# A transformer block on one core: block order in G0 and H0, bank order in U, and a bound on the weights checked one layer later

## The chip, the cores and the metric

One core of a Trainium2 chip runs the whole program. The metric is the device time of one execution in microseconds (us); lower is better. The kernel before takes 2025.21 us, the median of three runs (2024.83 to 2025.28).

## What is computed

Sixteen tiles of 512 tokens by 256 features go through two layers, all in float32: a linear attention with 16 heads and a gated feed-forward net with ternary weights, then a softmax attention over the 512 tokens of a tile and three chained linear maps with a tanh. Each of the four is added to its input, after a layer norm.

```python
x = x + _L0_attn_ref(_layernorm(x), ...)   # phi(q), phi(k) = silu + 1; kv = phi(k)^T v; out = phi(q) kv
x = x + _L0_ffn_ref(_layernorm(x), ...)
x = x + _L1_attn_ref(_layernorm(x), ...)   # softmax
x = x + _L1_ffn_ref(_layernorm(x), ...)

def _L0_ffn_ref(x, w1_w, w1_s, w2_w, w2_s, h1_w, h1_s, h2_w, h2_s, w3_w, w3_s):
    h = silu(_tlin(x, w1_w, w1_s)) * _tlin(x, w2_w, w2_s)      # 256 -> 1024
    h = gelu(_tlin(h, h1_w, h1_s), approximate=False)          # 1024 -> 1024
    h = gelu(_tlin(h, h2_w, h2_s), approximate=False)          # 1024 -> 1024
    return _tlin(h, w3_w, w3_s)                                # 1024 -> 256
    # _tlin(x, w, s) = einsum('bsi,oi->bso', x, w) * s, the entries of w are -1, 0 or 1
```

## The kernel before

The feed-forward net, called B, works on halves of a tile (256 tokens), features on the partitions. Its steps are U0 to U3 (w1 and w2, silu and product), G0 to G3 (h1, gelu), H0 to H3 (h2, gelu) and W (w3). Each U, G or H step makes 256 of the 1024 hidden features, in two output halves of 128. A letter and colon ahead of a step names its stage: a and p are the linear attention of a coming tile, c and d the softmax attention and end of an earlier tile, f, m and n small preparations.

Every activation is kept twice: a high half in 16 bits (`act_hi`; `last_hi` for what H makes) and the rest, the low half, in 32 bits (`act_lo`). Since ternary weights fit 16 bits exactly, a G or H step (`hidden`, L1164 to L1184) is two passes over the eight blocks of 128 input features: a high pass with weights read as 16-bit, and a low pass with 32-bit weights. Each block takes two matmuls, one for each output half. Steps with an even number run the high pass first, those with an odd number the low pass (L1126), so that neighbouring steps meet in the same kind. All 32 matmuls add into one PSUM bank. A U step (L1208 to L1229) does the same over two blocks for w1 and w2, which have a bank each (`n` = 0 and 1): the high pass over both banks, then the low pass over both, or the other way round.

G0 and H0 are the first steps to read what U or G made, so they alone wait, block pair by block pair: the high pass on `hi_ready`, the low pass on `ffn_ready` (L1172 to L1175). The last pair, blocks 6 and 7, is made by U3 or G3, which run directly ahead on TensorE (PE). For U3: ACT's silu on bank 0 (L1010), DVE's product with bank 1 (L818), DVE's copy to 16 bits (L822, the high half), POOL's difference (L673, the low half). For G3: two gelus and the copy on ACT (L1016, L1020), the difference on DVE (L826).

Every engine has an order of its steps written out by hand, for FIRST (the start, the first tile), BODY (14 rounds) and END. A round of BODY has both halves of a tile. In `PE_ORDERS` a step can be cut in two: `H0a` is its first pass and `H0b` its second, with other steps between. In the body's first half G0 is in one piece and H0 is cut: `... c:CS3 H0a c:CO1 c:CP2 H0b c:CO2 c:CP3 H1 ...`. In the second half both are cut: `G0a c:CFb G0b ... G3 a:AKV0 a:AKV1 a:AKV2 a:AKV3 H0a a:AS a:AQ a:AM H0b H1a a:AO ...`. There ACT runs G3 behind the four AKV steps. AKV makes phi(k) and v, AS kv, AQ phi(q), AM kv times the output weights, AO the output; CS, CP and CO are the scores, the transposed probabilities and the product with the values.

That the weights fit 16 bits is checked while they are there for the first time, in FIRST. Weights pass through a scratch tensor in DRAM and land in SBUF. A LOOK takes 2048 words of each partition: ACT squares and sums the low 16 bits of the first 1024, DVE takes the maximum of those of the other 1024 (L958). BOUND0 (w1, w2, two looks) and BOUND1 (h1, four looks) take the maximum of the high 16 bits of all words on DVE (L965) and compare it, and that of the scales, with limits. CHECK0 to CHECK3, one for each layer, add up the counts over the partitions on PE (L1386 to L1390) and let the flag decide which form of the layer's steps runs. DVE's order has LOOK00, LOOK01 and BOUND0 ahead of CHECK0, and LOOK10 to LOOK13 and BOUND1 ahead of a:AQ and CHECK1.

Of the kernel before, what the change touches and what calls it, by code (L numbers as in the profile page):

```python
# [311 lines left out]
def build(nc, a):  # L312
    with ExitStack() as ctx:
# [215 lines left out]
        def low_halves(j):  # L529

            halves = checked[j // 10].bitcast(U16).rearrange("p (n h) -> p n h", h=2)[:, :, 0]
            piece = halves[:, j % 10 * LOOK:(j % 10 + 1) * LOOK]
            return piece[:, :SQUARED], piece[:, SQUARED:]

        def high_halves(j):

            halves = checked[j // 10].bitcast(BF16).rearrange("p (n h) -> p n h", h=2)[:, :, 1]
            return halves[:, j % 10 * LOOK:(j % 10 + 1) * LOOK]

# [151 lines left out]
        def _(dve):  # L691
# [21 lines left out]
            def part(step, c, slots, share=""):  # L713
# [240 lines left out]
                elif kind == "LOOK":  # L954

                    dve.wait_ge(landed(j), 16)
                    at = LOW_AT[j // 10] + 2 * (j % 10)
                    dve.tensor_reduce(lowsum[:, at:at + 1], low_halves(j)[1], AX.X, ALU.max).then_inc(s["look_max"], 1)  # L958
                elif kind == "BOUND":

                    at = LOW_AT[j] + 2 * LOOKS[j]
                    which = ((0, 1), (2,))[j]
                    for n in range(LOOKS[j]):
                        dve.wait_ge(landed(10 * j + n), 16)
                        dve.tensor_reduce(widest[:, n:n + 1], high_halves(10 * j + n), AX.X, ALU.max, apply_absolute_value=True)  # L965
                    for n, layer in enumerate(which):
                        last = dve.tensor_reduce(widest[:, LOOKS[j] + n:LOOKS[j] + n + 1], scales[:, layer, :], AX.X, ALU.max,
                                                 apply_absolute_value=True)
# [123 lines left out]
        def _(pe):  # L1092
# [71 lines left out]
            def hidden(c, layer, weights, src, j, piece):  # L1164
# [3 lines left out]
                def emit(exact):  # L1168
                    passes = passes_of(j, exact)
                    for which in passes[len(passes) // 2 if piece == "b" else 0:len(passes) // 2 if piece == "a" else None]:  # L1170
                        for k in range(KH):
                            if j == 0 and k % 2 == 0 and which == "hi":  # L1172
                                pe.wait_ge(s["hi_ready"], c.value("hi_ready", k // 2 + 1 - PAIRS))
                            elif j == 0 and k % 2 == 0:
                                pe.wait_ge(s["ffn_ready"], c.value("ffn_ready", k // 2 + 1 - PAIRS))  # L1175
                            for o in range(2):
                                w = weights[:, k, (2 * j + o) * P:(2 * j + o + 1) * P]
                                lhsT, rhs = operands(which, w, act_whole[src][:, k, :], act_hi[src][:, k, :], act_lo[src][:, k, :])
                                last = pe.matmul(two(bank)[:, o, :], lhsT, rhs, start=k == 0 and o == 0 and which == passes[0],  # L1179
                                                 stop=k == KH - 1 and which == passes[-1], skip_group_check=True)  # L1180
# [5 lines left out]
            def part(step, c, slots, piece=""):  # L1186
# [21 lines left out]
                elif kind == "U":  # L1208
                    if j == 0 and piece != "b":
                        wait_half(c)  # L1210
                    def emit(exact):
                        passes, begun_at = passes_of(j, exact), {}
                        for which in passes:
                            for n in halves(piece, 2):
                                if which == passes[0]:
                                    begun_at[n] = to_fill(pe, c, "ffn_fill", n)
                                bank, done = begun_at[n]
                                for o in range(2):
                                    cols_o = slice((2 * j + o) * P, (2 * j + o + 1) * P)
                                    for k in range(KD):  # L1220
                                        lhsT, rhs = operands(which, w12[:, n, k, cols_o], half[:, k, :], half_hi[:, k, :],
                                                             half_lo[:, k, :])
                                        last = pe.matmul(two(bank)[:, o, :], lhsT, rhs,  # L1223
                                                         start=k == 0 and o == 0 and which == passes[0],
                                                         stop=k == KD - 1 and which == passes[-1], skip_group_check=True)
                                if which == passes[-1]:
                                    last.then_inc(done, 1)

# [211 lines left out]
```

## Time and profile before

| | |
|---|---|
| median of three runs | 2025.21 us |
| the profiled execution | 2029.02 us |
| its span, first to last instruction | 2027.2 us |
| mean granted clock of PE | 0.982 of full speed |
| busy: PE, DVE, ACT, POOL | 96%, 64%, 50%, 19% of the span |
| G and H, high pass (L1179) | 4096 matmuls, 274 ns each in the records |
| G and H, low pass (L1179) | 4096 matmuls, 284 ns each in the records |

PE is TensorE, DVE VectorE, ACT ScalarE, POOL GpSimd, SP the engine that issues the DMAs. L12 is line 12 of the kernel before. An idle time in brackets ends with the instruction in whose row it stands, and names what released it. Matmuls overlap, so a row's length is more than the sum of the distances between its matmuls.

### The profile page before, as it was taken

How to read it: one execution, taken by the hardware profiler on the slowest of the kernel's cores; microseconds unless marked ns; L12 is line 12 of the kernel's file. 1: busy time of each engine (PE TensorE's matmuls, PEld its weight loads, DVE VectorE, ACT ScalarE, POOL GpSimd, SP SyncE). 2: the span in 40 equal slices, each digit the busy share in tenths (PEclk: the TensorE clock that was granted, in tenths of full speed). 3: DMA queues.
4: the chain of work that ended last, by engine and by line, in shares of the span. 5: the costliest groups of instructions: out<-in, count | busy, mean ns of one | idle time of the engine just before them, and what ended most of it. 6: DMA issues, size and time to landing. Idle time of an engine off the chain costs nothing.

```text
span 2027.2 us, 37571 instructions
## 1 busy us (share of the span) xinstructions
PE 1949.4 (96%) x15288; PEld 1795.6 (89%) x15288; DVE 1299.5 (64%) x3308; ACT 1023.3 (50%) x1786; POOL 389.4 (19%) x344
## 2 busy tenths in 40 slices
PE   7899999999999999999999999999999999999998
PEld 6798989888998889989889898889988899898987
DVE  6745757566675666756567576666856667566456
ACT  2445445554454555546464455544545555464443
POOL 1111311112111121210213111121111212102121
PEclk8899999999999999999999999999999999999999
DMA  9500000000000000000000000000000000000000
GB/s 376 193 2 1 22 1 1 22 1 22 1 5 18 1 22 1 22 1 1 22 1 22 1 1 22 1 22 1 11 11 1 22 1 12 1 1 11 1 1 22
DMA packets 24531, 45.93 MB, mean 23 GB/s; under 512 B 1264, under 2 KB 21488, under 8 KB 24176
## 3 DMA queue, kind: packets, MB, share of 16 engines
q1 hardware_dynamic: 24352, 43.41, 6.2%
q8 instruction: 129, 2.11, 0.4%
q14 instruction: 50, 0.41, 0.1%
HBM read 35.02 MB, written 19.92 MB: 27 GB/s over the span
## 4 chain that ended last, share of the span: by engine, by line
PE 89%; ACT 6%; DVE 3%; DMA 1%; issue 1%; SPq 0%; DVEq 0%; ACTq 0%
PE ffn_fill L1179 43%; PE att_fill L1099 25%; PE ffn_fill L1223 11%; PE ffn_fill L1244 6%; ACT L1016 2%; PE att_fill L1197 1%; ACT act L1016 1%; PE att_fill L1322 1%; ACT act_hi L1020 1%; DVE act L818 1%; ACT act L1010 1%; DVE widest L965 1%; PE ffn_fill L1099 1%; DMA scratch_w2T<-in_w2T 1%; DMA w<-scratch_w1T 0%
## 5 line engine op out<-in xcount | busy, mean ns | idle before, releaser
L1179 PE MATMUL ffn_fill<-act_hi,h 128*128 128x256 f16 x4096 | 494.6, 274 | 49.1 <-ACT act_hi L1020 39.3
L1179 PE MATMUL ffn_fill<-act_lo,h 128*128 128x256 f32 x4096 | 518.4, 284 | 0.0
L1179 PEld LDWEIGHTS ffn_fill<-act_lo,h 128*128 128x128 f32 x4096 | 496.4, 189 | 2.7
L1179 PEld LDWEIGHTS ffn_fill<-act_hi,h 128*128 128x128 bf16 x4096 | 382.6, 98 | 124.6 <-ACT act_hi L1020 47.9
L1027 ACT ACTIVATE act<-ffn_fill,scales 128x256 f32<-128x256 f32 x256 | 107.4, 471 | 286.2 <-PE ffn_fill L1179 285.9
L673 POOL TENSOR_TENSOR act_lo<-act,act_hi 128x512 fp32r<-128x512 f32 x128 | 150.1, 1173 | 510.6 <-DVE act_hi L822 510.6
L656 POOL TENSOR_TENSOR rstd_B<-var_eps_B,minus_half 128x2 f32<-128x2 f32 x32 | 27.8, 869 | 825.6 <-DVE var_eps_B L704 825.6
L1010 ACT ACTIVATE act<-ffn_fill,scales 128x256 f32<-128x256 f32 x256 | 107.4, 471 | 155.0 <-PE ffn_fill L1223 155.0
L818 DVE SCALAR_TENSOR_TENSOR act<-ffn_fill,scales,act 128x256 f32<-128x256 f32 x256 | 111.9, 478 | 53.5 <-ACT act L1010 49.5
L804 DVE STREAM_TRANSPOSE half<-xn_b 32x128 f32<-32x128 f32 x464 | 140.3, 302 | 6.5
L1223 PE MATMUL ffn_fill<-half_lo,w 128*128 128x256 f32 x1024 | 141.7, 289 | 0.0
L826 DVE TENSOR_TENSOR act_lo<-act,act_hi 128x512 fp32r<-128x512 f32 x128 | 95.3, 744 | 64.0 <-ACT act_hi L1020 63.4
L1223 PE MATMUL ffn_fill<-half_hi,w 128*128 128x256 f16 x1024 | 129.9, 275 | 0.0
L1223 PEld LDWEIGHTS ffn_fill<-half_lo,w 128*128 128x128 f32 x1024 | 127.3, 190 | 0.9
L1016 ACT ACTIVATE act<-ffn_fill,scales 128x256 f32<-128x256 f32 x256 | 106.5, 467 | 38.9 <-PE ffn_fill L1179 38.0
L1244 PE MATMUL ffn_fill<-w,last_hi 128*128 128x256 f32 x512 | 123.9, 285 | 0.0
L1244 PE MATMUL ffn_fill<-w,act_lo 128*128 128x256 f32 x512 | 121.1, 280 | 0.0
L831 DVE TENSOR_TENSOR act_lo<-act,last_hi 128x512 fp32r<-128x512 f32 x128 | 88.1, 688 | 39.5 <-ACT last_hi L1031 38.3
L1223 PEld LDWEIGHTS ffn_fill<-half_hi,w 128*128 128x128 bf16 x1024 | 92.7, 98 | 14.4 <-issue 0.7
L788 DVE STREAM_TRANSPOSE turned<-xn 32x256 f32<-32x256 f32 x224 | 97.5, 435 | 2.9
L1244 PEld LDWEIGHTS ffn_fill<-w,last_hi 128*128 128x128 f32 x512 | 96.6, 189 | 0.3
L695 DVE BATCH_NORM_STATS2 st<-x 128x6 f32<-128x256 f32 x252 | 92.7, 416 | 6.2 <-DMA x<-in_L_attn_x 4.8
(249 smaller groups left out, 3635.6 us busy)
## 6 DMA issues: line engine op xcount, KB each, us to landing
x<-in_L_attn_x SPq DMA_DIRECT2D x16, 512.0 KB, 3.8
out<-x SPq DMA_DIRECT2D x15, 512.0 KB, 2.9
h<-scratch_h1T SPq DMA_DIRECT2D x2, 2048.0 KB, 12.6
h<-scratch_h2T SPq DMA_DIRECT2D x2, 2048.0 KB, 12.0
w<-scratch_w1T SPq DMA_DIRECT2D x1, 1024.0 KB, 9.4
w<-scratch_w2T SPq DMA_DIRECT2D x1, 1024.0 KB, 11.5
w<-scratch_w3T SPq DMA_DIRECT2D x1, 1024.0 KB, 8.0
rows<-in_rows SPq DMA_DIRECT2D x1, 640.0 KB, 5.7
```

The lines of the kernel that those rows point to most:

```text
L673: pool.tensor_tensor(act_lo[0][:, blocks], act_whole[0][:, blocks], act_hi[0][:, blocks], ALU.subtract).then_inc(s["ffn_ready"], 1)
L788: last = dve.transpose(into[:, :, :, here:here + SQ], own.xn[here:here + SQ].rearrange("p b (k n) -> p b k n", k=KD) [:, :, :, there:there ...
L804: last = dve.transpose(into[:, :, :, here:here + SQ], xn_b[here:here + SQ].rearrange("p b (k n) -> p b k n", k=KD) [:, :, :, there:there + ...
L818: last = dve.scalar_tensor_tensor(gated, two(bank)[:, o, :], scales[:, 1, 2 * j + o:2 * j + o + 1], gated, ALU.mult, ALU.mult)
L826: dve.tensor_tensor(act_lo[1][:, blocks], act_whole[1][:, blocks], act_hi[1][:, blocks], ALU.subtract).then_inc(s["ffn_ready"], 1)
L1010: last = act.activation(act_whole[0][:, 2 * j + o, :], two(bank)[:, o, :], ACT.Silu, scale=scales[:, 0, 2 * j + o:2 * j + o + 1])
L1016: last = act.activation(act_whole[1][:, 2 * j + o, :], two(bank)[:, o, :], ACT.Gelu, scale=scales[:, 2, 2 * j + o:2 * j + o + 1])
L1027: last = act.activation(last_whole[:, 2 * (j % WHOLES) + o, :], two(bank)[:, o, :], ACT.Gelu, scale=scales[:, 3, 2 * j + o:2 * j + o + 1])
L1099: last = pe.matmul(out, lhsT, rhs, start=n == 0, stop=n == len(pairs) - 1)
L1179: last = pe.matmul(two(bank)[:, o, :], lhsT, rhs, start=k == 0 and o == 0 and which == passes[0], stop=k == KH - 1 and which == passes[-1] ...
L1223: last = pe.matmul(two(bank)[:, o, :], lhsT, rhs, start=k == 0 and o == 0 and which == passes[0], stop=k == KD - 1 and which == passes[-1] ...
L1244: last = pe.matmul(bank[:, 0:D], view(part_of[:, k, b * P:(b + 1) * P]), view(w3[:, k, :]), start=k == 0 and half_n == 0, stop=k == KH - 1 ...
```

## The change

Three things change. G0 and H0 take blocks 0 to 5 high, then the same low, then blocks 6 and 7 high, then low. Where they are cut, piece a is blocks 0 to 3 high and low, and piece b blocks 4 and 5 high and low, then 6 and 7 high and low. U fills bank 0 wholly, low then high, and then bank 1, high then low. The bound on the words of w1, w2 and h1 is now one maximum over whole words in each LOOK on DVE, in place of the look at 1024 low halves and BOUND's reductions; ACT squares all 2048 low halves. BOUND0 and BOUND1 keep the scales and the comparisons, and go one layer later: BOUND0 counts for CHECK1, BOUND1 for CHECK2. LOOK20 to LOOK30 stay as they were.

```diff
 FIRST (plan), the lines that differ:
-    f:TA0 p:AO a:ANO a:LT LOOK00 LOOK01 BOUND0 f:TA1 m:BST0 a:AKV0 a:AKV1 f:TA2 m:BNO0 m:BT0 CHECK0
-    U0 U1 U2 U3 LOOK10 a:AB LOOK11 a:AKV2 LOOK12 a:AKV3 LOOK13 BOUND1 CHECK1 a:AS a:AQ
-    G0 a:AM G1 a:AO WIDE G2 LOOK20 LOOK21 FOLD0 TAKE0 G3 LOOK22 LOOK23 CHECK2 LOOK30
+    f:TA0 p:AO a:ANO a:LT LOOK00 LOOK01 f:TA1 m:BST0 a:AKV0 a:AKV1 f:TA2 m:BNO0 m:BT0 CHECK0
+    U0 U1 U2 U3 LOOK10 a:AB LOOK11 a:AKV2 LOOK12 a:AKV3 LOOK13 BOUND0 CHECK1 a:AS a:AQ
+    G0 a:AM G1 a:AO WIDE G2 LOOK20 LOOK21 FOLD0 TAKE0 G3 BOUND1 LOOK22 LOOK23 CHECK2 LOOK30
 DVE_ORDERS["FIRST"]
-    a:ANO LOOK01 BOUND0 p:AO a:LT m:BST0 f:TA1 CHECK0 m:BNO0 f:TA2 a:AKV0 m:BT0 a:AKV1 a:AKV2 a:AKV3 U0 LOOK10
-    LOOK11 LOOK12 a:AS LOOK13 BOUND1 a:AQ CHECK1 U1 U2 a:AM U3 a:AO LOOK20 WIDE G0 LOOK21 G1 LOOK22 LOOK23 TAKE0
-    CHECK2 LOOK30 G2 G3 CHECK3 ...
+    a:ANO LOOK01 p:AO a:LT m:BST0 f:TA1 CHECK0 m:BNO0 f:TA2 a:AKV0 m:BT0 a:AKV1 a:AKV2 a:AKV3 U0 LOOK10
+    LOOK11 LOOK12 a:AS LOOK13 BOUND0 a:AQ CHECK1 U1 U2 a:AM U3 a:AO LOOK20 WIDE G0 LOOK21 G1 LOOK22 LOOK23 TAKE0
+    BOUND1 CHECK2 LOOK30 G2 G3 CHECK3 ...
...
 DVE, LOOK
+                    layer, n = j // 10, j % 10
+                    if layer < 2:
+                        dve.tensor_reduce(widest[layer][:, n:n + 1], words(j), AX.X, ALU.max, apply_absolute_value=True)\
+                           .then_inc(s["look_max"], 1)
...
 DVE, BOUND
-                    for n in range(LOOKS[j]):
-                        dve.wait_ge(landed(10 * j + n), 16)
-                        dve.tensor_reduce(widest[:, n:n + 1], high_halves(10 * j + n), AX.X, ALU.max, apply_absolute_value=True)
...
+                    dve.wait_ge(s["look_max"], c.value("look_max"))
...
 PE
+            def passes_of(j, exact, ks):
+                order = ("whole",) if not exact else ("lo", "hi") if j % 2 else ("hi", "lo")
+                return [(which, k) for which in order for k in ks]
+            def sweep(j, exact, piece):
+                if j == 0:
+                    first, *rest = ((range(6), range(6, KH)) if not piece else
+                                    (range(KH // 2), range(KH // 2, 6), range(6, KH)))
+                    begin, end = passes_of(j, exact, first), [one for ks in rest for one in passes_of(j, exact, ks)]
+                else:
+                    every = passes_of(j, exact, range(KH))
+                    begin, end = every[:len(every) // 2], every[len(every) // 2:]
+                return {"a": begin, "b": end, "": begin + end}[piece]
...
 PE, U
+                        for n in halves(piece, 2):
+                            bank, done = to_fill(pe, c, "ffn_fill", n)
+                            passes = passes_of(1 - n, exact, range(KD))
+                            for at, (which, k) in enumerate(passes):
+                                for o in range(2):
...
+                            last.then_inc(done, 1)
...
 PE, CHECK
-                    pe.wait_ge(s["look_max"], c.value("look_max"))
+                    if j >= 2:
+                        pe.wait_ge(s["look_max"], c.value("look_max"))
                     pe.wait_ge(s["look_sum"], c.value("look_sum"))
-                    pe.wait_ge(s["bounds"], c.value("bounds"))
+                    wait(pe, s["bounds"], c.value("bounds"))
```

## Rows read from the trace of the kernel before

**Rows 1.** The page's chain that ended last, shares by engine.

```profile
PE 89%; ACT 6%; DVE 3%; DMA 1%; issue 1%; SPq 0%; DVEq 0%; ACTq 0%
```

**Rows 2.** PE's waits, whole span: us in total, times, longest us.

```profile
PE ffn_fill L1179 <- ACT act_hi L1020: 39.3, 31, 2.0
PE ffn_fill L1179 <- DVE act_hi L822: 9.5, 17, 0.6
```

**Rows 3.** Timeline, U into G0: start us, us, engine, line, op, tiles, count, [idle before].

```profile
899.50 1.92 PE L1223 MATMUL ffn_fill<-half_hi,w 128*128 128x256 f16 x16
...
903.16 1.05 PE L1223 MATMUL ffn_fill<-half_hi,w 128*128 128x256 f16 x8
...
904.04 1.47 PE L1179 MATMUL ffn_fill<-act_hi,h 128*128 128x256 f16 x12
...
906.08 0.61 PE L1179 MATMUL ffn_fill<-act_hi,h 128*128 128x256 f16 x4 [0.56 <-DVE act_hi L822]
906.10 1.16 POOL L673 TENSOR_TENSOR act_lo<-act,act_hi 128x512 fp32r<-128x512 f32 x1 [0.71 <-DVE act_hi L822]
```

**Rows 4.** Timeline, same round, H0 of the first half.

```profile
936.12 0.61 PE L1179 MATMUL ffn_fill<-act_hi,h 128*128 128x256 f16 x4 [0.79 <-ACT act_hi L1020]
...
937.97 0.19 ACT L1060 ACTIVATION_READ_ACCUMULATOR kv_b<-att_fill,sm 128x1 f32 x1
...
938.64 0.60 ACT L1064 ACTIVATE prob_t_hi<-att_fill 128x512 fp32r<-128x512 f32 x1 [0.48 <-PE att_fill L1322]
...
939.34 0.69 DVE L893 TENSOR_TENSOR prob_t_lo<-att_fill,prob_t_hi 128x512 fp32r<-128x512 f32 x1 [0.45 <-ACT prob_t_hi L1064]
...
940.33 0.28 PE L1099 MATMUL att_fill<-values_hi,prob_t_hi 128*128 128x256 f32 x1
```

**Rows 5.** Timeline, same round, H0 of the second half.

```profile
989.57 1.49 PE L1179 MATMUL ffn_fill<-act_hi,h 128*128 128x256 f16 x12
...
990.52 0.28 DVE L850 TENSOR_SCALAR xn<-xn 128x256 f32<-128x256 f32 x1
...
993.01 0.61 PE L1179 MATMUL ffn_fill<-act_hi,h 128*128 128x256 f16 x4 [1.96 <-ACT act_hi L1020]
```

**Rows 6.** Stretches (us, busy PE, PEld, DVE, ACT, POOL, PEclk, DMA); then chain pieces.

```profile
256.30:259.70 3.40, 3.40 (x15) 3.01 (x14) 1.02 (x2) 0.00 (x0) 0.00 (x0) 0.51 0.00 0
...
1853.80:1857.20 3.40, 3.40 (x17) 3.21 (x16) 0.58 (x2) 0.00 (x0) 0.00 (x0) 0.50 0.00 0
...
748.69 5.46 PE att_fill L1099 x32
...
870.36 7.05 PE att_fill L1099 x32
```

**Rows 7.** Timeline of PE in END: whole G and H passes.

```profile
1893.44 3.67 PE L1179 MATMUL ffn_fill<-act_hi,h 128*128 128x256 f16 x32
...
1900.74 3.23 PE L1179 MATMUL ffn_fill<-act_hi,h 128*128 128x256 f16 x28
1904.25 0.61 PE L1179 MATMUL ffn_fill<-act_hi,h 128*128 128x256 f16 x4 [0.28 <-ACT act_hi L1020]
```

**Rows 8.** The page's costliest groups: the low pass's weight loads (busy, mean ns).

```profile
L1179 PEld LDWEIGHTS ffn_fill<-act_lo,h 128*128 128x128 f32 x4096 | 496.4, 189 | 2.7
```

**Rows 9.** Timelines of ACT, DVE and PE in FIRST: looks, BOUND1, CHECK1.

```profile
53.51 1.06 ACT L1081 ACTIVATE act<-h 128x1024 f32<-128x1024 uint16 x1
...
54.91 3.46 DVE L958 TENSOR_REDUCE lowsum<-h 128x1 f32<-128x1024 uint16 x3
...
59.74 8.85 DVE L965 TENSOR_REDUCE widest<-h 128x1 f32<-128x2048 bf16 x4
...
69.18 0.59 PE L1099 MATMUL att_fill<-lowsum,ones 128*128 128x21 f32 x2 [7.72 <-DVE lowsum L973]
```

**Rows 10.** Timelines of PE and DVE in FIRST: CHECK2 and TAKE0's last instruction.

```profile
95.80 0.30 PE L1099 MATMUL att_fill<-lowsum,ones 128*128 128x29 f32 x2
...
96.73 0.69 DVE L936 TENSOR_TENSOR wf_lo<-att_fill,wf_hi 128x512 fp32r<-128x512 f32 x1
```

More of the change, by code:

```diff
@@ L176 @@
 LOOKS = [2 * KD * HID // LOOK, KH * HID // LOOK, KH * HID // LOOK, KH * D // LOOK]
-LOW_AT = [0, 3 * LOOKS[0] + 2, 0, 0]
-LOW_AT[2] = LOW_AT[1] + 3 * LOOKS[1] + 1
-LOW_AT[3] = LOW_AT[2] + 2 * LOOKS[2]
+LOW_AT = [0, LOOKS[0], 0, 0]
+WIDE_AT = [LOW_AT[1] + LOOKS[1], 0]
+LOW_AT[2] = WIDE_AT[0] + LOOKS[0] + 2
+WIDE_AT[1] = LOW_AT[2] + 2 * LOOKS[2]
+LOW_AT[3] = WIDE_AT[1] + LOOKS[1] + 1
 LOW_END = LOW_AT[1:] + [LOW_AT[3] + 2 * LOOKS[3]]
@@ L271 @@
     p:AST p:ANO PREP0 p:LT p:AKV0 SCALE p:AKV1 p:AKV2 a:ASTa p:AKV3 a:ASTb PREP1 f:TA0 p:AS p:AQ p:AM LOOK00
-    a:ANO LOOK01 BOUND0 p:AO a:LT m:BST0 f:TA1 CHECK0 m:BNO0 f:TA2 a:AKV0 m:BT0 a:AKV1 a:AKV2 a:AKV3 U0 LOOK10
-    LOOK11 LOOK12 a:AS LOOK13 BOUND1 a:AQ CHECK1 U1 U2 a:AM U3 a:AO LOOK20 WIDE G0 LOOK21 G1 LOOK22 LOOK23 TAKE0
-    CHECK2 LOOK30 G2 G3 CHECK3 BST1 BNO1 H0 H1 n:BST0 H2 H3 BT1 W0 U0 U1 U2 U3 n:BNO0 n:NT0a G0 n:NT0b G1 G2
+    a:ANO LOOK01 p:AO a:LT m:BST0 f:TA1 CHECK0 m:BNO0 f:TA2 a:AKV0 m:BT0 a:AKV1 a:AKV2 a:AKV3 U0 LOOK10
+    LOOK11 LOOK12 a:AS LOOK13 BOUND0 a:AQ CHECK1 U1 U2 a:AM U3 a:AO LOOK20 WIDE G0 LOOK21 G1 LOOK22 LOOK23 TAKE0
+    BOUND1 CHECK2 LOOK30 G2 G3 CHECK3 BST1 BNO1 H0 H1 n:BST0 H2 H3 BT1 W0 U0 U1 U2 U3 n:BNO0 n:NT0a G0 n:NT0b G1 G2
     n:NTL0 G3 H0 H1 H2 H3 W1"""),
@@ L401, in build @@
         flag = sb("flag", [P, 5])
-        widest = sb("widest", [P, max(LOOKS) + 2])
+        widest = [sb("widest_w12", [P, LOOKS[0] + 2]), sb("widest_h1", [P, LOOKS[1] + 1])]
         raw_wkv = kv_b[:].rearrange("p (k a) d -> p k (a d)", k=KD)
@@ L532, in low_halves, with words @@
             piece = halves[:, j % 10 * LOOK:(j % 10 + 1) * LOOK]
[L533 to L538, printed above, removed]
+            return (piece, None) if j < 20 else (piece[:, :SQUARED], piece[:, SQUARED:])
+        def words(j):
+            return checked[j // 10].bitcast(F32)[:, j % 10 * LOOK:(j % 10 + 1) * LOOK]
         def in_halves(w):
@@ L956, in part @@
                     dve.wait_ge(landed(j), 16)
[L957 to L965 removed]
+                    layer, n = j // 10, j % 10
[3 more added lines that the diff above has]
+                    else:
+                        at = LOW_AT[layer] + 2 * n
+                        dve.tensor_reduce(lowsum[:, at:at + 1], low_halves(j)[1], AX.X, ALU.max).then_inc(s["look_max"], 1)
+                elif kind == "BOUND":
+                    which, at = ((0, 1), (2,))[j], WIDE_AT[j]
+                    dve.wait_ge(small_loaded, 16 * 3)
                     for n, layer in enumerate(which):
[L967 removed]
+                        last = dve.tensor_reduce(widest[j][:, LOOKS[j] + n:LOOKS[j] + n + 1], scales[:, layer, :], AX.X, ALU.max,
                                                  apply_absolute_value=True)
@@ L1168, in emit @@
                 def emit(exact):
[L1169 to L1180, printed above, removed]
+                    passes = sweep(j, exact, piece)
+                    for n, (which, k) in enumerate(passes):
+                        if j == 0 and k % 2 == 0 and which == "hi":
+                            pe.wait_ge(s["hi_ready"], c.value("hi_ready", k // 2 + 1 - PAIRS))
+                        elif j == 0 and k % 2 == 0:
+                            pe.wait_ge(s["ffn_ready"], c.value("ffn_ready", k // 2 + 1 - PAIRS))
+                        for o in range(2):
+                            w = weights[:, k, (2 * j + o) * P:(2 * j + o + 1) * P]
+                            lhsT, rhs = operands(which, w, act_whole[src][:, k, :], act_hi[src][:, k, :], act_lo[src][:, k, :])
+                            last = pe.matmul(two(bank)[:, o, :], lhsT, rhs, start=piece != "b" and n == 0 and o == 0,
+                                             stop=piece != "a" and n == len(passes) - 1, skip_group_check=True)
                     if piece != "a":
@@ L1211, in emit @@
                     def emit(exact):
[L1212 to L1217, printed above, removed]
+                        for n in halves(piece, 2):
+                            bank, done = to_fill(pe, c, "ffn_fill", n)
+                            passes = passes_of(1 - n, exact, range(KD))
+                            for at, (which, k) in enumerate(passes):
                                 for o in range(2):
                                     cols_o = slice((2 * j + o) * P, (2 * j + o + 1) * P)
[L1220 to L1227, printed above, removed]
+                                    lhsT, rhs = operands(which, w12[:, n, k, cols_o], half[:, k, :], half_hi[:, k, :],
+                                                         half_lo[:, k, :])
+                                    last = pe.matmul(two(bank)[:, o, :], lhsT, rhs, start=at == 0 and o == 0,
+                                                     stop=at == len(passes) - 1, skip_group_check=True)
+                            last.then_inc(done, 1)
                     ffn_products(c, 0, emit)
```

12 lines of the change are left out of this document (6 added, 6 removed).

## The prediction

> **What bounds the kernel now.** I read the chain by engine first [rows 1]: 89% of what ended last is PE. So the time is PE's matmuls, their clock and their waits; a saving elsewhere counts only where PE waits. Next, PE's waits [rows 2]: the two long rows are lines where G0 or H0 asks for the high half of its last blocks: 31 times for ACT, 17 times for DVE. Then the places themselves. Matmuls overlap: twelve begin 0.109 us apart (1.31 us), while their row is 1.47 us long [rows 3]. So an idle of 0.56 us costs 0.56 + 0.16 = 0.72 us; I add 0.16 us to each idle.
>
> **G0, in one piece, 17 times** (first half of all 14 body rounds, second half of FIRST, both halves of END). Before, 12 matmuls (blocks 0 to 5, high) begin at 904.04 and blocks 6 and 7 wait until 906.08: 0.72 us [rows 3]. After, 24 matmuls stand ahead: 12 x 0.109 + 12 x 0.117 = 2.7 us, so block 6 is asked for at 906.75, 0.7 us after its high half came. What is late next is the low half, POOL's: 906.10 + 1.16 = 907.26 [rows 3], wanted four matmuls later, at about 907.2. That is even to within 0.1 us. U's new bank order gives it room: bank 0 of U3 is full after 8 of 16 matmuls instead of 12, 4 x 0.115 = 0.46 us earlier, so ACT's silu ends earlier; DVE then waits for bank 1, which fills when it did, so I take 0.4 us. Sum: 17 x 0.72 = **12.2 us** gained, bound below 17 x 0.6 = 10 us.
>
> **H0a in the first half, 14 times.** The wait is 0.79 + 0.16 = 0.95 us [rows 4]. After, H0a is blocks 0 to 3, high and low: 16 matmuls as before, and nothing late is asked for; H0b takes the late blocks after CO1 and CP2. Part comes back. CP2's copy on ACT began at 938.64, released by PE, but ACT was busy until 937.97 + 0.19 = 938.16: the copy gains 0.48 us, not 0.95. DVE's low half then ends at 939.34 + 0.69 - 0.48 = 939.55; CO2, which waits for it, began at 940.33 and is now asked for at 939.38 [rows 4]. With 0.1 us for the signal that is a new wait of 0.3 us, with H1, CP3 and CO3 behind it on PE. Net 0.65 x 14 = **9.1 us** (0.35 to 0.95 each: 5 to 13 us).
>
> **H0a in the second half, 14 times.** 1.96 + 0.16 = 2.12 us [rows 5]: ACT runs G3's gelu behind four AKV steps. After, H0a runs from 989.57 for 1.83 us, to 991.4. AS follows on PE and asks for phi(k), which DVE has ready at 990.52 + 0.28 = 990.80: 0.6 us to spare. The late high half, there at 993.0, is now asked for by H0b, behind AS, AQ and AM, some 5 us later. Sum: 14 x 2.12 = **29.7 us**.
>
> **The clock behind that wait.** In 11 of the 14 rounds a stretch of 3.4 us right behind it has a granted clock of 0.5, half of 2.4 GHz; the first and the last are in [rows 6]. The same 32 matmuls of AS and AQ take 7.05 us with it and 5.46 us without [rows 6]. No wait of 0.72 or 0.95 us is followed by one. With the wait gone I expect none: 11 x 1.59 = **17.5 us**.
>
> **H0 in one piece, 3 times** (FIRST's second half, END's two): 0.28 + 0.16 = 0.44 us [rows 7]; 24 matmuls cover it: **1.3 us**.
>
> **More changes between high and low.** A change to low begins with 32-bit weights. Per body round they grow by 11: four U steps +2 in each half, G0 +1 (in pieces +2), H0 in pieces +2 each; with FIRST and END some 170. Price: 16 high and 16 low take 903.16 - 899.50 = 3.66 us [rows 3], 32 and 32 take 1900.74 - 1893.44 = 7.30 us [rows 7]; two of the first minus one of the second is 0.02 us for one more change. Groups of four stand in no row; a loss up to 0.08 us is the first rival's. Sum: **3.4 us** lost (0 to 14).
> A load of low weights takes 189 ns [rows 8], 80 ns more than the 109 ns between two high matmuls; those 80 ns in the open are the upper end.
> The Trainium skill (TensorE: Matmul & The Clock Gate, section Weight-path perf modes) speaks against the change here: only weights that are not FP32 get the fast load, so every change to low starts with a slow one. By that rule 14 us would be lost and the time be 1964 us; the trace's runs of 16 show a quarter of it.
>
> **The checks, in FIRST.** Before, DVE looks at 1024 low halves (three in 3.46 us, 1.15 each) and then, in BOUND1, at four times 2048 high halves (8.85 us, 2.2 each); CHECK1 waits for it on PE for 7.72 us, with U3, AM and all of G behind [rows 9]. A maximum over 2048 words does not stand in the trace; its bounds are one such look, 1.15, and twice the high-half look, 4.4; I take 2.2, that of the row with as many elements. So the six looks of layers 0 and 1 grow by 1.05 and the six of BOUND go: per look 1.15 + 2.2 becomes 2.2. Four of them lie directly ahead of CHECK1, two ahead of a:LT, AKV and U0, which feed the same chain: 6 x 1.15 = 6.9 us earlier. BOUND0's three small instructions stand where BOUND1's stood, even. ACT squares 2048 instead of 1024 (1.06 becomes about 2.1 [rows 9]); six more microseconds lie on ACT, ahead of AKV3, U0 and AQ there, but end before DVE's looks. No DMA moves, so SP's queue and POOL's order stay.
> Added wait: CHECK2 now needs BOUND1, which DVE runs behind TAKE0. Before, CHECK2 started at 95.80; TAKE0's last instruction ends at 96.73 + 0.69 = 97.42 [rows 10]. The small instructions took from 59.74 + 8.85 = 68.59 to 69.18, 0.6 us [rows 9]. So PE waits until 98.0, 2.2 us, with G3b, H0a and CHECK3 behind it. Net 6.9 - 2.2 = **4.7 us** gained. Between: up to 2 us more where PE comes sooner out of the half clock it has there, 1.6 us less if the new wait is followed by a stretch at 0.5 as in [rows 6]. If a word look costs 4.4, 13 us are lost; if 1.15, 6 us more are gained.
>
> **Sum.** 12.2 + 9.1 + 29.7 + 17.5 + 1.3 - 3.4 + 4.7 = 71.1 us. The profiled execution took 2029.02 us, its span 2027.20, with 1.82 around it; it is 3.8 us above the median of 2025.21. I take the same 71 us off the median: **1954 us**.
>
> **Rivals.** (a) A dear change of weights: 0.08 us instead of 0.02 costs 170 x 0.06 = 10 us more: 1964. For it: the load is longer than the spacing. Against: runs of 16. (b) The half clock stays: it could follow AS's narrow matmuls and not the wait. Then 17.5 us stay: 1971; for it, only that AS always stands there; against, three rounds with AS but without it. (c) The 2.12 us move instead of going: AS or AO, freed, wait for DVE's phi(k) or phi(q), and the half clock stays with it: 1954 + 29.7 + 17.5 = 2001. Against: 0.6 us to spare. (d) Nothing gained, because the waits are replaced one for one: 2025. (e) Slower: at every change of weight width PE lets the last matmul run out and loads in the open. It must cost 0.02 + 71 / 170 = 0.44 us to cross; at 0.6 it gives 2025.2 + 27 = 2052. Against: even the 0.16 us tail, paid in full, is too little, and in [rows 3, 7] not even that is paid.
>
> **How the numbers follow.** Forecast 1954 (0.70, with its own range 1944 to 1962: CO2's wait none or double, CHECK2's clock, the start up to 2 us better), (a) 0.09, (b) 0.10, (c) 0.06, (d) 0.02, (e) 0.03. The range goes from 1944, where nothing returns at CO2 and the start gains most, to 1974, above (b). Some 0.2%, 4 us, is what a measurement of this kernel can tell from no change: faster 0.95 (forecast, a, b, c), same 0.02, slower 0.03.
>
> **What would show it.** PE's waits for G0's and H0's high halves gone; no granted clock of 0.5 between 180 and 2000; a body round of about 118.4 us (121.67 between the two rows of [rows 6], less 0.72, 0.65 and 2.12, plus 0.22) instead of 121.7 or, with the half clock, 123.3; a small wait at CO2; CHECK1 some 7 us sooner and CHECK2 waiting 2 us. It is wrong if AS, AO or CO2 wait for more than 0.5 us, if four high and four low matmuls take more than 0.95 us, or if a word look takes far from 2.2 us.

## The result and the profile after

| | before | after |
|---|---|---|
| median | 2025.24 us (2024.83 to 2026.1) | 1951.73 us (1950.91 to 1952.01) |
| ratio | | 0.9636 [0.9619, 0.9653] |
| the profiled execution, its span | 2029.02 us, 2027.2 us | 1951.98 us, 1950.2 us |

The changed kernel is 73.5 us faster; 1954 were predicted, 71.1 less than before. Line numbers shift: in the kernel after, G and H are L1195 (before L1179), U L1236, W L1255, other products L1104. First the page's busy line and its chain by engine, to set beside [rows 1]; then PE's waits (us in total, times, longest us), to set beside [rows 2].

```profile
PE 1926.6 (99%) x15288; PEld 1777.7 (91%) x15288; DVE 1291.6 (66%) x3302; ACT 1027.3 (53%) x1786; POOL 389.6 (20%) x344
...
PE 96%; DVE 2%; DMA 1%; issue 1%; ACT 1%; SPq 0%; DVEq 0%; ACTq 0%
```

```profile
PE att_fill L1213 <- DVE xn L711: 3.4, 2, 2.6
PE att_fill L1104 <- issue: 2.8, 1, 2.8
...
PE att_fill L1104 <- DVE lowsum L977: 2.0, 1, 2.0
...
PE att_fill L1104 <- DVE flag L981: 0.8, 1, 0.8
```

The two long rows of [rows 2], 39.3 and 9.5 us, have no successor: no wait for `act_hi` is left, and what is left stands in FIRST and END. ACT's share of the chain falls from 6% to 1%. Next the stretches of the body (columns as in [rows 6], the clock third from the end).

```profile
68.60:500.00 431.40, 429.36 (x3480) 398.75 (x3480) 275.00 (x698) 226.80 (x399) 82.95 (x72) 1.00 0.05 17
500.00:1000.00 500.00, 500.00 (x4020) 463.26 (x4019) 340.80 (x887) 271.49 (x470) 107.10 (x91) 1.00 0.03 10
1000.00:1500.00 500.00, 500.00 (x4004) 462.51 (x4003) 336.89 (x872) 276.21 (x474) 99.68 (x85) 1.00 0.03 10
1500.00:1942.00 442.00, 436.17 (x3492) 403.28 (x3490) 288.60 (x744) 221.75 (x398) 87.78 (x77) 1.00 0.02 6
```

From 500 to 1500 us PE is busy without a break; the idle in the first and last row is CHECK2's wait (2.04 us) and END's. The granted clock is 1.00, so 2.4 GHz. A mean over 500 us would hide one short stretch, but windows of 1.7 us show none below 1.00 from 69 to 1941 us either: none of the eleven stretches at half of it behind [rows 6] is left. Three places of one round, from PE's timeline (start us, us, engine, line, operation, tiles, count, [idle before]): U3 into G0, as [rows 3]; H0 cut by CO1 and CP2 in the first half, with CO2, as [rows 4]; H0 of the second half and AS, as [rows 5].

```profile
867.93 1.49 PE L1195 MATMUL ffn_fill<-act_hi,h 128*128 128x256 f16 x12
869.18 1.66 PE L1195 MATMUL ffn_fill<-act_lo,h 128*128 128x256 f32 x12
870.68 0.61 PE L1195 MATMUL ffn_fill<-act_hi,h 128*128 128x256 f16 x4
871.05 2.62 PE L1195 MATMUL ffn_fill<-act_lo,h 128*128 128x256 f32 x20
...
900.74 0.60 PE L1195 MATMUL ffn_fill<-act_hi,h 128*128 128x256 f16 x4
901.10 0.71 PE L1195 MATMUL ffn_fill<-act_lo,h 128*128 128x256 f32 x4
901.65 0.61 PE L1195 MATMUL ffn_fill<-act_hi,h 128*128 128x256 f16 x4
902.02 0.72 PE L1195 MATMUL ffn_fill<-act_lo,h 128*128 128x256 f32 x4
902.68 0.39 PE L1104 MATMUL att_fill<-values_hi,prob_t_hi 128*128 128x256 f32 x1
...
952.07 1.05 PE L1195 MATMUL ffn_fill<-act_hi,h 128*128 128x256 f16 x8
952.88 1.19 PE L1195 MATMUL ffn_fill<-act_lo,h 128*128 128x256 f32 x8
953.90 1.95 PE L1104 MATMUL att_fill<-xn,kv_b 128*128 128x128 f32 x16
```

Blocks 6 and 7 follow at once in G0 and in H0b. CO2 begins at 902.68; four low matmuls at 0.117 us from 902.02, the second of a piece some 0.09 us late, would let it begin at 902.58, so CO2 waits about 0.1 us. AS follows H0a at once, at 953.90, with no wait. Last the first tile: PE's three places where the checks make it wait, and DVE's looks and BOUND1 (as [rows 9, 10]).

```profile
60.15 0.36 PE L1104 MATMUL att_fill<-lowsum,ones 128*128 128x10 f32 x2 [2.81 <-issue]
...
62.39 2.04 PE L1104 MATMUL att_fill<-wo,kv 128*128 128x256 f32 x4 [0.85 <-DVE flag L981]
...
89.94 0.37 PE L1104 MATMUL att_fill<-lowsum,ones 128*128 128x23 f32 x2 [2.04 <-DVE lowsum L977]
```

```profile
50.45 6.66 DVE L960 TENSOR_REDUCE widest_h<-h 128x1 f32<-128x2048 f32 x3
...
57.36 2.28 DVE L960 TENSOR_REDUCE widest_h<-h 128x1 f32<-128x2048 f32 x1
...
88.67 0.69 DVE L937 TENSOR_TENSOR wf_lo<-att_fill,wf_hi 128x512 fp32r<-128x512 f32 x1
89.28 0.15 DVE L970 TENSOR_REDUCE widest_h<-scales 128x1 f32<-128x8 f32 x1
```

A look over 2048 words takes 2.28 us. CHECK1 comes at 60.15 instead of 69.18, CHECK2 waits 2.04 us behind TAKE0, as forecast. AM, at 62.39, waits for CHECK1's flag, which DVE reads behind phi(q): this was not forecast.

Where the time went, by the starts of W's first matmul in the two traces:

| stretch | predicted | measured |
|---|---|---|
| FIRST to its first W (checks, five changes) | 4.6 | 6.33 |
| FIRST, second half | 1.08 | 0.93 |
| body, first halves, each | 1.27 | 1.42 |
| body, second halves, each, without half clock before | 2.00 | 2.08 |
| body, half clock, 11 stretches, each | 1.59 | 1.62 |
| body in all | 63.3 | 66.6 |
| END | 2.16 | 2.24 |
| behind the last W | 0 | 0.98 |
| profiled execution | 71.1 | 77.0 |

The rows of single halves are the typical ones; in the trace after, two halves are 0.15 and 0.24 us longer. The 0.98 us behind the last W are hardly the change's doing: before, END has a stretch at half clock from 2007.4 us, behind waits of 1.50 and 0.83 us; after, it has the same waits, 1.50 and 0.82 us, and no such stretch behind them. Among the versions below, the one with U's banks alone has none there either, and the one with phi(q) between has one again.

The profiled execution of before lies 3.8 us above its median, that of after 0.25 us, so the medians differ by 73.5.

### The profile page after: what moved, and what is told of

Same layout as the page of the kernel before. It is cut to its first block, busy times and chain, and to the rows that moved or that the text cites. A ratio compares the mean times of both kernels' runs of the same rounds, so it can differ in the third digit from the quotient of the medians.

```text
span 1950.2 us, 37568 instructions
## 1 busy us (share of the span) xinstructions
PE 1926.6 (99%) x15288; PEld 1777.7 (91%) x15288; DVE 1291.6 (66%) x3302; ACT 1027.3 (53%) x1786; POOL 389.6 (20%) x344
## 4 chain that ended last, share of the span: by engine, by line
PE 96%; DVE 2%; DMA 1%; issue 1%; ACT 1%; SPq 0%; DVEq 0%; ACTq 0%
PE ffn_fill L1195 48%; PE att_fill L1104 26%; PE ffn_fill L1236 12%; PE ffn_fill L1255 6%; PE att_fill L1213 1%; PE att_fill L1333 1%; DMA scratch_w2T<-in_w2T 1%; PE ffn_fill L1104 1%; DMA w<-scratch_w1T 0%; DVE widest_h L960 0%; ACT act L1086 0%; PE ffn_fill L1366 0%; SPq L569 0%; DVE late_sm L899 0%; PE ffn_fill L1361 0%
## 5 line engine op out<-in xcount | busy, mean ns | idle before, releaser
L1195 PE MATMUL ffn_fill<-act_lo,h 128*128 128x256 f32 x4096 | 544.8, 286 | 0.0
L1195 PEld LDWEIGHTS ffn_fill<-act_lo,h 128*128 128x128 f32 x4096 | 502.1, 189 | 4.1 <-POOL act_lo L674 0.4
L1195 PE MATMUL ffn_fill<-act_hi,h 128*128 128x256 f16 x4096 | 504.2, 274 | 0.0
L1195 PEld LDWEIGHTS ffn_fill<-act_hi,h 128*128 128x128 bf16 x4096 | 378.8, 98 | 66.5 <-issue 15.2
L1236 PE MATMUL ffn_fill<-half_lo,w 128*128 128x256 f32 x1024 | 161.9, 293 | 0.4 <-issue 0.4
L1236 PEld LDWEIGHTS ffn_fill<-half_lo,w 128*128 128x128 f32 x1024 | 133.1, 189 | 2.4 <-issue 0.9
L1236 PE MATMUL ffn_fill<-half_hi,w 128*128 128x256 f16 x1024 | 134.9, 275 | 0.0
L1255 PE MATMUL ffn_fill<-w,last_hi 128*128 128x256 f32 x512 | 124.0, 285 | 0.0
L1255 PE MATMUL ffn_fill<-w,act_lo 128*128 128x256 f32 x512 | 121.1, 279 | 0.0
L1236 PEld LDWEIGHTS ffn_fill<-half_hi,w 128*128 128x128 bf16 x1024 | 90.2, 98 | 14.7 <-issue 0.3
L1255 PEld LDWEIGHTS ffn_fill<-w,last_hi 128*128 128x128 f32 x512 | 96.5, 188 | 0.5 <-DVE act_lo L832 0.2
```

The source lines that it names most:

```text
L1195: last = pe.matmul(two(bank)[:, o, :], lhsT, rhs, start=piece != "b" and n == 0 and o == 0, stop=piece != "a" and n == len(passes) - 1, sk ...
L1236: last = pe.matmul(two(bank)[:, o, :], lhsT, rhs, start=at == 0 and o == 0, stop=at == len(passes) - 1, skip_group_check=True)
L1255: last = pe.matmul(bank[:, 0:D], view(part_of[:, k, b * P:(b + 1) * P]), view(w3[:, k, :]), start=k == 0 and half_n == 0, stop=k == KH - 1 ...
```

## Experiments

**One part alone.** Three kernels, each the kernel before with one part of the change.

```diff
 e1: only hidden() with the new sweep; e2: only U's loop:
+                        for n in halves(piece, 2):
+                            passes = [(which, k) for which in passes_of(1 - n, exact) for k in range(KD)]
 e3: only LOOK, BOUND and CHECK with their places in FIRST
```

> The kernel before with nothing but the new block order of G0 and H0; U's banks and the checks stay. My theory, from the terms of the prediction: 12.2 + 9.1 + 29.7 + 17.5 + 1.3 = 69.8 us gained, less about 50 changes of weight width at up to 0.02 us, so about 1956 us, and no granted clock of 0.5 in the body. Rival: without U's new bank order the low half of U3's blocks comes up to 0.4 us after G0 asks for it, in 17 products, 7 us, so about 1963 us with a small wait of G0 for POOL. Second rival: the order alone is worth nothing, since the waits only move to AS and AO: 2001 us or more.

Measured: 1959.25 us, ratio 0.9663 [0.965, 0.9676], 68 us gained. The order carries nearly everything. The waits did not move to AS or AO, and no half clock is in the body. It is 3 us short of the first theory. In the trace the first half of a round takes 60.39 us instead of after's 60.21, and the idle time of PE's weight loads (busy us, mean ns, idle us before) says for whom:

```profile
L1194 PEld LDWEIGHTS ffn_fill<-act_lo,h 128*128 128x128 f32 x4096 | 501.8, 189 | 7.1 <-POOL act_lo L673 3.6
```

3.6 us, some 0.2 us in each G0 in one piece, is POOL's low half: the rival's mechanism at half its price.

> The kernel before with nothing but U's banks filled one after the other. My theory: bank 0 of U3 is full 0.46 us earlier, so the high half that G0 waits for comes up to 0.4 us earlier in 17 products, 7 us gained, less 118 changes at up to 0.02 us, 2.4 us: about 2021 us. Rival 1, a change costs 0.08 us: 9.4 us lost against 7 gained, about 2028 us. Rival 2, DVE waits for bank 1 and not for ACT, so that nothing comes earlier and changes cost nothing: 2025 us.

Measured: 2023.51 us, ratio 0.9982 [0.9973, 0.9991], so 1.8 to 5.5 us gained. PE's wait for U3's high half is

```profile
PE ffn_fill L1179 <- DVE act_hi L822: 3.0, 17, 0.2
```

where [rows 2] has 9.5: 0.38 us less in each of 17, the forecast 0.4. A first half takes 61.25 us instead of 61.63. The first theory holds, the dear change of width doesn't.

> The kernel before with nothing but the new checks: one maximum over words in each of the six looks, BOUND0 and BOUND1 one layer later. My theory: CHECK1 comes 7 to 9 us earlier, CHECK2 then waits 2.2 us behind TAKE0, net 4.7 to 6.5 us gained, so 2019 to 2020.5 us, and all of it lies ahead of the first W. Rival: what CHECK1 gains is lost again in the wait of CHECK2 and in a stretch at half clock behind it, 3.8 us together, so 2022 us or more.

Measured: 2022.97 us, ratio 0.9979 [0.9969, 0.9988], so 2.4 to 6.3 us gained. In the trace the first W starts 6.40 us earlier, and that stays 6.4 us up to the fifth W. The interval takes in theory and rival both; it is the trace that decides for the theory. Both kernels keep the wait of 2.12 us and with it the stretches at half clock: ten in each trace, eleven in that of before. Their number is not fixed, and the times of the second kernel spread over 8 us (2018.49 us at a mean granted clock of 0.985, 2026.58 us at 0.981), where those of the changed kernel spread over 1.1.

The three gains add up to 68.3 + 3.6 + 4.3 = 76 us, the whole change gave 74. U's banks alone shorten a wait that the new order takes away anyway, so a sum somewhat too large was to be expected; but 2 us are within what the three intervals leave open.

**H0 put back, all else changed.**

```diff
-                if j == 0:
+                if j == 0 and layer == 1:
...
```

> The changed kernel with H0 alone put back to its old order (H0a all high, H0b all low); G0, U and the checks stay changed. My theory: the wait of 2.12 us returns in 14 second halves and brings the stretches at half clock with it, 29.7 + 17.5 us, the 0.95 us in 14 first halves return less the small wait at CO2, 9 to 11 us, and 1.3 us in the whole H0: 58 to 60 us, so about 2011 us, with granted clock near 0.5 behind the wait in most rounds. Rival: the half clock had to do with something else that the change took away (G0's waits, or long runs in one width), so it stays away: about 1993 us, all clocks full in the body.

Measured: 2009.73 us, ratio 0.9909 [0.9895, 0.9922]; 58 us of the 74 lost again. PE's timeline and the clock around the H0 of one second half:

```profile
1592.26 0.61 PE L1195 MATMUL ffn_fill<-act_hi,h 128*128 128x256 f16 x4 [1.96 <-ACT act_hi L1024]
1592.70 3.12 PE L1104 MATMUL att_fill<-xn,kv_b 128*128 128x128 f32 x16
```

```profile
1586.00:1590.00 4.00, 4.00 (x24) 3.15 (x23) 2.44 (x8) 1.75 (x4) 0.00 (x0) 1.00 0.00 0
1590.00:1593.20 3.20, 1.24 (x12) 0.93 (x11) 0.05 (x1) 2.15 (x4) 0.00 (x0) 1.00 0.00 0
1593.20:1596.60 3.40, 3.40 (x17) 3.21 (x16) 0.67 (x2) 0.00 (x0) 0.00 (x0) 0.51 0.02 5
```

The wait is back to the hundredth, and the clock falls to 0.51 right behind it, in 9 of 14 rounds. From AS to AM it is 6.19 us here and 4.60 us in the kernel after: 1.59, as forecast. The first halves got their old order back as well, with its wait (0.78 us, 60.94 us a half), and have no half clock. So the half clock belongs to the long wait and not to the order; in five rounds the same wait had none, and what tells those apart no run shows.

**The price of a change of width.** G1 to G3 and H1 to H3 take each block high, then low.

```diff
-                    every = passes_of(j, exact, range(KH))
+                    every = [one for k in range(KH) for one in passes_of(j, exact, [k])]
```

> The changed kernel, but G1 to G3 and H1 to H3 take every block of 128 features high and then low (odd steps low and then high), so that the weights change width every two matmuls: 14 more changes in each of 6 x 32 products, 2688 in all; the sums are the same. My theory, from runs of 16 in the kernel before (0.02 us a change) and from runs of four in the changed one (8 matmuls in 0.91 us, next to nothing): 0 to 0.02 us each, so 1952 to 2006 us. Rival a, the longer load of low weights stands in the open, 0.08 us: about 2167 us. Rival e, PE lets the last matmul run out at each change, 0.44 us or more: 3130 us or more.

Measured: 1974.97 us, ratio 0.9739 [0.9724, 0.9754]: 23.2 us more. The 2688 count every change, to low and back to high; the prediction's prices are for one change to low, with the way back. Of these PE's order in the trace has 1344 more than the changed kernel, so 23.2 / 1344 = 0.017 us each. PE's timeline, pairs of high and low:

```profile
902.79 0.39 PE L1195 MATMUL ffn_fill<-act_hi,h 128*128 128x256 f16 x2
902.94 0.48 PE L1195 MATMUL ffn_fill<-act_lo,h 128*128 128x256 f32 x2
903.27 0.39 PE L1195 MATMUL ffn_fill<-act_hi,h 128*128 128x256 f16 x2
```

From 902.79 to 903.27 are 0.48 us, against 2 x 0.109 + 2 x 0.117 = 0.45 without a change: at two matmuls of a kind PE still hides nearly all of the next load. Rivals (a) and (e) of the prediction, 0.08 and 0.44 us, are out by a factor of some 5 and 25; even (a) would have made 1952 + 1344 x 0.08 = 2059 us.

**U put back, all else changed.**

```diff
+                        passes, begun_at = old_passes(j, exact), {}
+                        for which in passes:
+                            for n in halves(piece, 2):
```

> The changed kernel with U's banks filled as before (high over both, then low over both). My theory: G0 asks for the low half of the last blocks when POOL has it, even to within 0.1 us, so at most 2 us lost; 118 fewer changes at up to 0.02 us give up to 2.4 us back: 1949.5 to 1953.5 us. Rival: POOL's low half now comes 0.4 us late in 17 products: about 1958.5 us, with a wait of G0 for POOL in the profile.

Measured: 1953.42 us, ratio 0.9631 [0.9618, 0.9644], not to be told from the whole change by the times. By the traces the part from the second W on takes 2.64 us longer. A first half takes 60.40 us instead of 60.21, and U3 into G0 is

```profile
870.77 0.61 PE L1199 MATMUL ffn_fill<-act_hi,h 128*128 128x256 f16 x4
871.32 2.65 PE L1199 MATMUL ffn_fill<-act_lo,h 128*128 128x256 f32 x20
...
870.09 1.17 POOL L674 TENSOR_TENSOR act_lo<-act,act_hi 128x512 fp32r<-128x512 f32 x1 [0.71 <-DVE act_hi L823]
```

The low pass starts 0.55 us behind the high one, not 0.37 as in the kernel after: POOL ends at 871.26. Second halves, where G0 is cut, take 57.93 us instead of 57.96: 0.03 us, for the one change to low that PE's order has less there.

**The waits that the checks left.** CHECK2 needs nothing that TAKE0 makes, so BOUND1 can stand ahead of it on DVE.

```diff
-    ... LOOK22 LOOK23 TAKE0 BOUND1 CHECK2
+    ... LOOK22 LOOK23 BOUND1 TAKE0 CHECK2
```

> The changed kernel with BOUND1 ahead of TAKE0 in DVE's order instead of behind it. My theory: CHECK2's wait of 2.04 us (with 0.16 us of run-out) goes, its flag is still read behind TAKE0, and nobody asks for that before H0: about 1949.6 us. Rival: G3's second piece or H0 is held by something else just as long: 1951.7 us.

Measured: 1948.32 us, ratio 0.9609 [0.9596, 0.9622]: 3.4 us, more than the wait. Two kernels on one chip asked whether this is real.

> The changed kernel as it is, on the same chip as the next two, so that fractions of a per cent can be compared: 1952 us, 0.9636 of the kernel before. If the difference between it and the version with BOUND1 ahead of TAKE0 is the wait alone, that version is 2.2 us faster; if it was a difference between chips, nothing.

> BOUND1 ahead of TAKE0 again, beside the changed kernel on the same chip. My theory: 2.2 us faster than it, 1949.6 us. Rival: the 3.4 us seen between two chips, or nothing.

Measured: 1951.92 us (1951.76 to 1952.19) and 1948.78 us (1948.34 to 1949.6). The gain is 3.1 us and no matter of chips; 2.2 was too small. This trace of the changed kernel shows what the other did not:

```profile
88.00:90.00 2.00, 1.80 (x13) 1.51 (x14) 1.40 (x3) 0.00 (x0) 0.00 (x0) 0.80 1.07 365
90.00:92.00 2.00, 2.00 (x11) 1.43 (x10) 0.51 (x1) 0.69 (x2) 0.00 (x0) 0.50 0.03 10
```

Half clock stands behind CHECK2's wait. From CHECK2 to CHECK3 it is 5.45 us here, 3.78 us in the first trace, where the clock stayed 1.00, and 4.23 us with BOUND1 early (with a wait of 0.34 us within). So the wait costs 2.2 us, and up to 1.7 us more there when the clock falls behind it, as the prediction allowed. But the two traces of the changed kernel reach the first W at the same time, 107.00 and 106.91 us, since in the second the half clock behind CHECK1 is shorter, 3.4 us (from 61.9) instead of 6.8 (from 61.7). With BOUND1 early the first W comes at 103.42 and 104.13 us, with 3.4 and 6.8 us at half clock. The gain is shown; how much of the 0.9 us beyond the wait is the clock's is not.

Then the 2.81 us at CHECK1. They end with BOUND0, and DVE has BOUND0 behind four looks of which CHECK1 needs none. DVE's order in three versions, all with BOUND1 ahead of TAKE0:

```diff
-    LOOK11 LOOK12 a:AS LOOK13 BOUND0 a:AQ CHECK1 U1 U2 a:AM U3 a:AO LOOK20
+    e8:  LOOK11 LOOK12 BOUND0 a:AS CHECK1 LOOK13 a:AQ U1 U2 a:AM U3 a:AO LOOK20
+    e11: LOOK11 LOOK12 BOUND0 a:AS CHECK1 U1 U2 U3 a:AM a:AQ a:AO LOOK13 LOOK20
+    e12: LOOK11 LOOK12 BOUND0 a:AS CHECK1 U1 a:AQ a:AM U2 U3 a:AO LOOK13 LOOK20
```

> The changed kernel with BOUND1 ahead of TAKE0, BOUND0 ahead of U0's product, and DVE reading CHECK1's flag ahead of LOOK13 and phi(q). My theory: besides CHECK2's 2.2 us, CHECK1's wait of 2.81 us for BOUND0 and AM's of 0.85 us for the flag go: 5 to 5.9 us gained, about 1946 us. Rival: PE then waits for what DVE makes later, since LOOK13 and phi(q) still take their 5 us of DVE and U1 and U2 stand behind them: G0 or AO takes the wait over and 1949 us is all that comes.

Measured: 1948.43 us, ratio 0.961 [0.9596, 0.9623]: nothing over BOUND1 alone. CHECK1 comes 2 us sooner, and PE then waits 3.5 us for a bank that U1's product on DVE frees:

```profile
PE ffn_fill L1236 <- DVE act L819: 3.5, 1, 3.5
```

> BOUND1 ahead of TAKE0, BOUND0 ahead of a:AS, and on DVE CHECK1's flag, then U1, U2 and U3 ahead of AM, phi(q) and LOOK13, which goes behind AO. The version with both bounds early gained nothing at CHECK1, since U3 then waited 3.47 us for U1's product on DVE, behind LOOK13 and phi(q). My theory: with U1 ahead of these that wait goes too, and CHECK1's 2.81 us and AM's 0.85 us are gained at last: 3.6 us below the version with BOUND1 alone. Rival: AO takes over, since DVE has phi(q) later: it would wait some 1 to 3.5 us and leave 0 to 2.5 us of the gain.

Measured: 1950.25 us, ratio 0.9623 [0.961, 0.9637]: 1.5 us worse than BOUND1 alone, by the rival, which had AO's wait at 3.5 us at most. AO waits 5.27 us, until phi(q) is there at 67.38. PE's, DVE's and POOL's timelines there:

```profile
62.59 0.99 DVE L855 TENSOR_SCALAR qz_hi<-xn 128x512 fp32r<-128x512 f32 x1
63.62 1.63 DVE L858 SCALAR_TENSOR_TENSOR qz_lo<-xn,qz_hi 128x512 fp32r<-128x512 f32 x1
65.18 1.48 DVE L855 TENSOR_SCALAR qz_hi<-xn 128x512 fp32r<-128x512 f32 x1
66.69 0.69 DVE L858 SCALAR_TENSOR_TENSOR qz_lo<-xn,qz_hi 128x512 fp32r<-128x512 f32 x1
...
67.48 0.77 PE L1104 MATMUL att_fill<-m_parts,qz_hi 128*128 128x256 f32 x2 [5.27 <-issue]
...
62.15 1.16 POOL L674 TENSOR_TENSOR act_lo<-act,act_hi 128x512 fp32r<-128x512 f32 x1 [0.36 <-DVE act_hi L823]
63.26 3.11 POOL L652 TENSOR_TENSOR x<-x,rows 128x512 f32<-128x512 f32 x2
```

> As the version with U1 to U3 ahead of phi(q), but DVE takes U1, then phi(q) and AM, then U2, U3, AO and LOOK13. There AO waited 5.27 us for phi(q), which DVE made while POOL's 3.11-us addition ran (0.99, 1.63 and 1.48 us for instructions that take 0.42 and 0.69 us else). My theory: U3's bank is free after U1, phi(q) is ready before POOL's addition begins and before AO asks for it, so CHECK1's 2.81 us and AM's 0.85 us are gained: 3.7 us less than the version with BOUND1 alone, a ratio to the kernel before of 0.9614 - 0.0018 = 0.9596, about 1945 us. Rival: U2 and U3, now behind phi(q) on DVE, hold G0's second piece for as long: ratio 0.961 or more.

Measured: 1944.85 us (1943.69 to 1945.49), ratio 0.959 [0.9577, 0.9603], whose interval lies below that of the changed kernel on its second chip, [0.9616, 0.9643]: faster than the kernels before and after. Its gain over BOUND1 alone is 3.9 us by the medians; the two intervals just touch ([0.9601, 0.9628] there), but the first W comes at 99.13 us instead of 103.42 and 104.13. CHECK1 comes at 57.42, AO at 62.86 after a short wait, instead of at 67.21 and 67.93 in the two traces with BOUND1 alone:

```profile
62.86 0.50 PE L1104 MATMUL att_fill<-m_parts,qz_hi 128*128 128x256 f32 x2 [0.45 <-DVE m_parts L871]
```

From 57 to 80 us the clock is 1.00 throughout, where it was 0.67 and 0.64 from 60 to 65 and from 65 to 70 us in the first trace of the kernel after.

## Why the prediction was right, point by point

**What bounds the kernel** held: with PE's waits for high halves gone, PE has 96% of the chain instead of 89%, and what is left of waiting is in FIRST and END. A body round takes 60.21 + 57.96 = 118.2 us, where about 118.4 were expected.

**G0 in one piece**: 0.72 us each, gained whole. The tie at POOL's low half is decided by U's banks, as far as they go: with the old banks G0 loses 0.2 us, where the prediction had them even within 0.1 us; with the new ones next to nothing, 0.4 us over the whole span. The 0.4 us of room that it gave to U's order is the 0.38 us measured with U alone.

**H0a, first half**: the wait went; CO2's new wait is about 0.1 us instead of 0.3. G0's 0.72 and 0.85 us here, less five changes of width, make 1.48 us for each first half; 1.42 were measured, 0.15 more than forecast, 2.1 us over 14.

**H0a, second half**: 2.08 against 2.00 net. AS had its phi(k) in time; rival (c) is out.

**The clock**: 1.59 us each in the forecast, 1.62 by the trace (a second half before takes 61.66 us with such a stretch and 60.04 without), all gone. With H0 put back they return, with their wait. Rival (b) is out.

**Changes of width**: the price held, 0.017 us for the 0.02 that was taken from a difference of two long rows. The count was a little high: PE's order goes from high to low 296 times before and 453 times after, 157 more and not 170, so 2.7 us were lost and not 3.4. (Block order alone adds 108 and U's banks alone 49; the expectations for these two kernels had about 50 and 118.) The rule that only weights that are not FP32 get the fast load (the Trainium skill, TensorE: Matmul & The Clock Gate, section Weight-path perf modes) is borne out by the page of the profile: 98 ns for a load of high weights, 189 ns for low, in the kernel after. But that hardly lengthens the path: the low matmuls, each with such a load, begin 0.117 us apart, so the load lies beside the matmuls before it; 14 us by that rule were not lost.

**H0 in one piece**: 0.93 us in FIRST and 2.24 in END, with G0's, against 1.08 and 2.16. A wait of H0 in FIRST's first half was left out: 0.30 us at 98.15 before, gone after.

**Checks**: the word look took 2.28 us for the 2.2 taken. CHECK1 comes 9.0 us sooner. 7.0 of it is DVE's looks and bounds: DVE is 2.4 us earlier at AO's addition behind the first two looks (37.52 us instead of 39.96), and from LOOK10 to CHECK1 it takes 9.70 us instead of 14.27. The other 2.0 are gained between these two and are mostly the clock's, the "up to 2 us more" of the forecast, though ahead of CHECK1 and not behind it. PE at AKV0 and the clock there (the figure third from the end), before, then after:

```profile
41.89 0.79 PE L1099 MATMUL att_fill<-wkv_hi,xt_hi 128*128 128x512 f32 x1 [3.97 <-DVE xt_lo L778]
...
41.50:48.00 6.50, 6.11 (x16) 4.84 (x17) 5.93 (x16) 0.54 (x2) 0.71 (x1) 0.50 1.18 484
```

```profile
39.45 0.50 PE L1104 MATMUL att_fill<-wkv_hi,xt_hi 128*128 128x512 f32 x1 [0.48 <-DVE xt_lo L779]
...
38.50:61.00 22.50, 18.72 (x116) 14.96 (x115) 20.97 (x39) 15.81 (x25) 1.87 (x2) 1.00 1.00 382
```

Before, PE waits 3.97 us for DVE, which is at the first looks and BOUND0, and then runs 12 products of AKV and U's transposes at half clock; after, it waits 0.48 us and keeps the full clock. From AKV0 to U0 it takes 9.34 us before and 7.52 after. From CHECK1 to FOLD0's products 1.0 us is lost again, most of it AM's 0.85 us for the flag, which the forecast missed. CHECK2's wait is 2.04 + 0.16 us for 2.2. With the 0.46 us of H0 above, the net is 6.3 us for 4.7.

**From the profile to the median**: 71 us were taken off a median, but the terms came from an execution 3.8 us above it. The terms were 6 us short of the trace (77.0), and the two errors offset each other in part: 73.5 by the medians.

## What to carry to other kernels

Where an engine waits for the last pieces of its input, look whether the work that needs both parts of the early pieces can stand ahead of them; a change of operand width that overlaps the running matmul is no reason not to. Price a wait with what the clock does behind it: 2.1 us of waiting cost 3.7 us in 9 to 11 of 14 rounds. A check that is moved off the path leaves waits on both of its ends, and moving one instruction ahead of another on the engine that serves it only helps when everything that the jumped ones serve is asked for later.

## What was not expected of the hardware

Some of DVE's instructions stretch while POOL works. In the version with U1 to U3 ahead of phi(q) they took 0.99, 1.63 and 1.48 us beside POOL's subtraction and additions and 0.69 us once these had ended; alone, those forms take 0.42 and 0.69 us. The Trainium skill (SBUF — State Buffer, section SBUF: two separate sides) says that GpSimd shares one pair of ports with those DVE instructions that run in a two-port mode or read two inputs from SBUF (the latter against a GpSimd instruction that reads SBUF too), and that whichever starts first holds the pair for its whole instruction. The rows agree: POOL's two additions took 3.11 us there and 2.53 us in the version with phi(q) between, where DVE had no phi(q) beside them. That each waited for the other inside its instructions fits this, but is argued and not shown. Whether the form with one input (0.42 us alone) ran in a two-port mode no row shows. A form that reads one of its two inputs from PSUM did not stretch, and did not stretch POOL. In END of the kernel after, two such instructions took 1.40 us beside three additions of POOL in 3.77; in the body one takes 0.75 us with POOL idle:

```profile
1894.07 1.40 DVE L876 SCALAR_TENSOR_TENSOR qz_lo<-att_fill,z_bias,qz_hi 128x512 fp32r<-128x512 f32 x2
1894.30 3.77 POOL L652 TENSOR_TENSOR x<-x,rows 128x512 f32<-128x512 f32 x3 [1.64 <-DVE late_xn L711]
...
881.32 0.75 DVE L876 SCALAR_TENSOR_TENSOR qz_lo<-att_fill,z_bias,qz_hi 128x512 fp32r<-128x512 f32 x1
```

Half clock does not follow a wait every time. The same 2.12 us brought it in 11, 10, 10 and 9 of 14 rounds in four traces. The 2.04 us at CHECK2 brought it in four of six traces with that wait, and in one of the two of the changed kernel. END before has it behind a wait of 0.83 us, some 6 us after one of 1.50. What tells these apart no run here shows.
